# A two-layer graph and mixture-of-experts kernel: routed expert blocks of 128 slots in place of 256

## The chip, the cores and the metric

The kernel runs on one core of one Trainium2 chip. The metric is the device time of one execution in microseconds (us), as the median of several runs. All arithmetic of the stages discussed here is in f32.

## The reference, cut to what matters

The network has 6250 nodes of 256 features and 100,000 edges, and two layers. Each layer adds a graph part and a mixing part to `x`, then a feed-forward part. The change touches the feed-forward part of layer 0, a mixture of 8 experts of which each node uses its best 2:

```python
def _L0_ffn_ref(x, gamma, beta, Wr, br, W1, b1, W2, b2):      # E = 8, K = 2, D = 256, H = 512
    xn = (x - mu) * rsqrt(var + EPS) * gamma + beta
    logits = xn @ Wr + br
    top_vals, top_idx = top_k(logits, K)
    w_full = softmax(top_vals) spread over the chosen experts, zero elsewhere
    for e in range(E):
        h = gelu(xn @ W1[e] + b1[e])
        y = y + (h @ W2[e] + b2[e]) * w_full[..., e, None]
```

## The kernel before, in words

The nodes are padded to T = 49 tiles of P = 128 (NP = 6272). The kernel is a chain of stages, each a block of its own in which the engines meet only through semaphores, with a barrier at its end: edge tables, projections of layer 0, `layer0_graph_and_attention`, `layer0_routes`, `layer0_experts`, `layer1_projections`, `layer1_outputs`.

`layer0_routes` normalises every node, writes the rows to the DRAM table `xe_table`, picks two experts for each node and gives each of the 2 x 6272 (node, expert) pairs a place in a list of slots. The list is cut into blocks of `SLOTS = SUB * P` slots, and every block belongs to one expert; an expert's last block may be partly empty. The number of blocks is fixed when the kernel is built, so that any routing fits: `BLOCKS = 2 * NP // SLOTS + NEXP - 1`. It writes `block_expert` (one expert number per block) and `slot_token` (one node number per slot, 128 slots to a column, `SLOT_TILES` columns). The list of nodes per slot is built by one-hot comparisons on VectorE (lines 1167 to 1172) whose width is `SLOT_TILES`.

`layer0_experts` runs over all BLOCKS blocks, used or not, in straight-line code. For block i:

- GpSimd gathers `SUB` times 128 rows of `xe_table` by `slot_token` (line 1266), into one of four buffers.
- The Sync queue reads the expert's number and loads its two weight arrays, 514 KB (`w_1`, line 1248) and 640 KB (`w_2`, line 1249), into one of `WB = 4` buffers. The load of block i + 4 is issued when block i's result is ready, right after the write of that result to `y_table` (line 1254).
- TensorE transposes the rows (`turn`, line 1306), ScalarE copies them out with scale and shift (line 1274), TensorE computes the hidden layer with weights stationary and slots streaming (`up`, line 1316), ScalarE applies Gelu (line 1283), TensorE computes the output with hidden slots stationary and 256 columns of `w_2` streaming (`down`, line 1327), VectorE adds the bias (line 1295).

TensorE's order is written out by hand:

```python
turn(0)
for i in range(BLOCKS):
    up(i)
    if i + 1 < BLOCKS:
        turn(i + 1)
    if i:
        down(i - 1)
down(BLOCKS - 1)
```

`up(i)` waits for the copy of its transposed rows and for both weight arrays. `turn` waits for the gather. Hidden values, results and the PSUM tiles of `up` and `down` have two buffers each, so has the copied transposed input. The one PSUM tile of `turn` is shared by all blocks. Later `layer1_projections` gathers two rows of `y_table` for each node by `places` (98 gathers of 128 rows).

One f32 matmul of the code stands in the trace as two matmul instructions and two weight loads; a transpose stands as one.

Of the kernel before, what the change touches and what calls it, by code (L numbers as in the profile page):

```python
# [26 lines left out]
D = 256  # L27
# [10 lines left out]
HEADS = 8  # L38
FF = 1024
NEXP, HID = 8, 512  # L40
SUB = 2
SLOTS = SUB * P
BLOCKS = 2 * NP // SLOTS + NEXP - 1
SLOT_TILES = BLOCKS * SUB
WB = 4
# [38 lines left out]
def load_columns(eng, out, vector):  # L84

    return eng.dma_start(out, vector.rearrange("(c p) -> p c", p=P), allow_slow_non_contiguous=True)
# [1131 lines left out]
def layer0_experts(nc, g):  # L1218

    with ExitStack() as ctx:  # L1220
# [5 lines left out]
        w_1, w_2 = sb("d_w1", [P, WB, W1_ROW]), sb("d_w2", [P, WB, W2_ROW])  # L1226
        rows_in = sb("d_rows", [P, 4, SUB, D])
        xe_t = sb("d_xet", [P, 2, 2, SLOTS])
        hidden = sb("d_hidden", [P, 2, HC, SLOTS])
        y = sb("d_y", [P, 2, SUB, D])  # L1230
        turned_ps = bank("d_turn")
        up_ps = [[bank("d_up" + str(b) + n) for n in "ab"] for b in range(2)]
        down_ps = [bank("d_down0"), bank("d_down1")]
# [3 lines left out]
        y_out = [sem("d_y_out0"), sem("d_y_out1")]  # L1237
# [3 lines left out]
        @block.sync  # L1241
        def _(sp):
            load_columns(sp, gamma[:, :], g.w["L0_ffn_gamma"]).then_inc(s["weights"], 16)
            load_columns(sp, beta[:, :], g.w["L0_ffn_beta"]).then_inc(s["weights"], 16)

            def load(i):
                e = sp.value_load(g.block_expert[0:1, i:i + 1], min_val=0, max_val=NEXP - 1)
                sp.dma_start(w_1[:, i % WB, :], g.w["L0_ffn_up"][bass.ds(e * P, P), :]).then_inc(w_in[i % WB], 16)
                sp.dma_start(w_2[:, i % WB, :], g.w["L0_ffn_down"][bass.ds(e * P, P), :]).then_inc(w_in[i % WB], 16)
            for i in range(WB):  # L1250
                load(i)
            for i in range(BLOCKS):
                sp.wait_ge(s["y_ready"], i + 1)
                sp.dma_start(g.y_table[i * SLOTS:(i + 1) * SLOTS, :].rearrange("(r p) n -> p r n", p=P), y[:, i % 2, :, :]).then_inc(y_out[i % 2], 16)
                if i + WB < BLOCKS:
                    load(i + WB)
            for b in range(2):
                sp.wait_ge(y_out[b], 16 * (BLOCKS // 2))

        @block.gpsimd  # L1260
        def _(pool):
            for i in range(BLOCKS):
                if i >= 4:
                    pool.wait_ge(s["turned_done"], i - 3)
                for r in range(SUB):
                    pool.indirect_dma_start(rows_in[:, i % 4, r, :], None, g.xe_table[:, :],  # L1266
                                            bass.IndirectOffsetOnAxis(ap=g.slot_token[:, i * SUB + r:i * SUB + r + 1], axis=0)).then_inc(gathered[i % 4], 16)

# [20 lines left out]
        @block.vector  # L1289
        def _(dve):  # L1290
            for i in range(BLOCKS):
                dve.wait_ge(s["down_done"], i + 1)
                if i >= 2:
                    dve.wait_ge(y_out[i % 2], 16 * (i // 2))
                dve.tensor_tensor(y[:, i % 2, :, :], down_ps[i % 2][:, :].rearrange("p (r n) -> p r n", r=SUB),  # L1295
                                  w_2[:, i % WB, HC * D:HC * D + D].unsqueeze(1).broadcast_to([P, SUB, D]), ALU.add).then_inc(s["y_ready"], 1)

        @block.tensor
# [1123 lines left out]
```

## Time and profile before

| | |
|---|---|
| median of 3 runs | 4665.18 us (4664.5 to 4670.34) |
| the profiled execution's own time | 4670.79 us |
| its span, first to last instruction | 4669.0 us |
| TensorE busy (share of the span) | 3492.9 us (75%) |
| VectorE, GpSimd, ScalarE busy | 2822.6, 2519.9, 1446.4 us |
| `layer0_experts`, first weight load to the next stage | 1789 to 2217 us of the span |

In the rows below PE is TensorE's matmuls, PEld its weight loads (they overlap PE), DVE is VectorE, ACT ScalarE, POOL GpSimd and SPq the Sync engine's issuing of DMAs. In a timeline a line is: start in us, length in us, engine, line of the code, operation, output<-inputs, shape, count of instructions merged, and in brackets the idle time before them with what ended it. Spans of matmuls are modelled to their end and overlap each other: the distance between starts is the pace.

### The profile page before, as it was taken

The page shows a single profiled execution, that of the slowest core. Times are in us where ns is not written, and L with a number is a line of the kernel's source. Part 1 is how long each engine was busy: PE and PEld are TensorE (multiplying, and loading weights), DVE is VectorE, ACT ScalarE, POOL GpSimd, SP SyncE. Part 2 cuts the span into 40 slices and gives each one's busy share as a digit, 9 for nine tenths or more (in the row PEclk, how much of TensorE's full clock was granted, in tenths as well). Part 3 has the DMA queues.
Part 4 walks back from the last instruction along what each step waited for, and adds up shares of the span by engine and source line. Part 5 has one row for each costly group of instructions (what it writes and reads, how often), then busy time and mean ns, then how long its engine had stood idle before and what let it go on. Part 6 is the DMA issues. An engine that isn't in the chain of part 4 may idle for free. (4 is left out here: it accounts for less than half of the span.)

```text
span 4669.0 us, 65973 instructions
## 1 busy us (share of the span) xinstructions
PE 3492.9 (75%) x18715; PEld 2894.8 (62%) x18715; DVE 2822.6 (60%) x7961; ACT 1446.4 (31%) x3679; POOL 2519.9 (54%) x2788
## 2 busy tenths in 40 slices
PE   0396787787778767999368377777877777777777
PEld 0275666666666666888368366666666666666665
DVE  5454666566666553000665577777777777777775
ACT  0152111111111132333123344444444444444443
POOL 0004777777777602221530666666666676666662
PEclk9998999999999859999689677877778787777777
DMA  3103333333333314665334322222222222222221
GB/s 122 27 31 93 101 102 100 101 100 101 100 100 102 89 56 163 233 234 191 111 116 136 86 77 74 79 76 75 72 76 77 77 77 69 81 75 78 77 74 22
DMA packets 271845, 447.40 MB, mean 96 GB/s; under 512 B 50544, under 2 KB 193355, under 8 KB 271627
## 3 DMA queue, kind: packets, MB, share of 16 engines
q0 software_dynamic: 94752, 264.28, 20.4%
q1 hardware_dynamic: 176987, 181.84, 12.1%
q8 instruction: 50, 0.82, 0.1%
q14 instruction: 56, 0.46, 0.0%
HBM read 386.02 MB, written 66.36 MB: 97 GB/s over the span
## 5 line engine op out<-in xcount | busy, mean ns | idle before, releaser
L1785 POOL DMA_INDIRECT e_messages<-att_table,e_sources x882 | 866.5, 982 | 310.0 <-issue 264.9
L785 POOL DMA_INDIRECT b_messages<-sup_table,b_sources x882 | 854.7, 969 | 286.2 <-issue 225.7
L948 PE MATMUL b_agg<-b_messages,b_spread 128*128 128x256 f32 x1764 | 481.8, 442 | 191.6 <-DMA b_messages<-sup_table,b_sources 191.6
L948 PEld LDWEIGHTS b_agg<-b_messages,b_spread 128*128 128x128 f32 x1764 | 393.7, 226 | 279.7 <-issue 190.2
L2226 PE MATMUL e_aggps<-e_messages,e_spread 128*128 128x260 f32 x1764 | 474.0, 435 | 10.9 <-DVE e_messages L2030 10.9
L2226 PEld LDWEIGHTS e_aggps<-e_messages,e_spread 128*128 128x128 f32 x1764 | 383.6, 221 | 110.5 <-issue 27.9
L1768 POOL TENSOR_SCALAR e_rootin<-e_norm 128x1 f32<-128x1 f32 x147 | 220.1, 1497 | 309.8 <-ACT e_squares L1887 152.7
L1266 POOL DMA_INDIRECT d_rows<-xe_table,slot_token x112 | 105.9, 945 | 408.9 <-PE d_turn L1306 259.1
L845 DVE TENSOR_SCALAR b_spread<-node,e_dst,e_weight 128x128 f32<-128x128 f32 x882 | 235.7, 359 | 104.1 <-PE b_agg L948 74.7
L2029 DVE TENSOR_TENSOR e_messages<-e_messages,e_ex 128x2304 f32<-128x2304 f32 x98 | 250.3, 2554 | 50.0 <-ACT e_ex L1856 50.0
L1295 DVE TENSOR_TENSOR d_y<-d_down,d_w 128x512 f32<-128x512 f32 x56 | 38.8, 692 | 386.9 <-PE d_down L1327 386.9
L825 ACT COPY b_gathered<-b_agg 128x256 f32<-128x256 f32 x49 | 18.3, 372 | 723.4 <-PE b_agg L948 723.4
L1771 POOL TENSOR_TENSOR e_r<-e_rootin,e_exponent 128x1 f32<-128x1 f32 x147 | 193.9, 1319 | 26.9 <-POOL e_rootin L1768 26.9
L994 PE MATMUL b_up<-b_h1t,b_w 128*128 128x128 f32 x1568 | 188.1, 278 | 22.6 <-ACT b_h1t L830 22.6
L1327 PE MATMUL d_down<-d_w,d_hidden 128*128 128x256 f32 x896 | 202.5, 379 | 0.0
L994 PEld LDWEIGHTS b_up<-b_h1t,b_w 128*128 128x128 f32 x1568 | 178.7, 192 | 34.3 <-ACT b_h1t L830 34.3
L955 PE MATMUL b_down<-b_w,b_hidden 128*128 128x256 f32 x784 | 177.5, 379 | 1.7 <-ACT b_hidden L834 1.2
L1327 PEld LDWEIGHTS d_down<-d_w,d_hidden 128*128 128x128 f32 x896 | 166.0, 190 | 20.3
L1887 ACT ACTIVATE e_squares<-e_mixed 128x512 f32<-128x512 f32 x49 | 31.0, 632 | 454.1 <-DVE e_mixed L2072 454.1
L2067 DVE RECIPROCAL e_divisor<-e_divisor 128x512 f32<-128x512 f32 x49 | 164.3, 3353 | 3.6
L955 PEld LDWEIGHTS b_down<-b_w,b_hidden 128*128 128x128 f32 x784 | 145.2, 190 | 20.0 <-ACT b_hidden L834 1.4
L834 ACT ACTIVATE b_hidden<-b_up,b_b 128x128 f32<-128x128 f32 x392 | 112.0, 368 | 136.5 <-PE b_up L994 136.5
(441 smaller groups left out, 7895.5 us busy)
## 6 DMA issues: line engine op xcount, KB each, us to landing
d_w<-L_ffn_down SPq DMA_DIRECT2D x56, 640.0 KB, 5.0
d_w<-L_ffn_up SPq DMA_DIRECT2D x56, 514.0 KB, 3.8
conv<-c_conv SPq DMA_DIRECT2D x49, 384.0 KB, 2.8
e_conv<-conv SPq DMA_DIRECT2D x49, 384.0 KB
y_table<-d_y SPq DMA_DIRECT2D x56, 256.0 KB, 2.2
b_messages<-sup_table,b_sources POOLq DMA_INDIRECT x882
e_messages<-att_table,e_sources POOLq DMA_INDIRECT x882
att_table<-c_table SPq DMA_DIRECT2D x49, 134.0 KB, 2.0
```

The costliest lines, as they stand in the source:

```text
L785: pool.indirect_dma_start(messages[:, b, j, :], None, g.sup_table[:, :], bass.IndirectOffsetOnAxis(ap=sources[:, b, j:j + 1], axis=0)).the ...
L845: last = dve.tensor_scalar(spread[:, half, j, :], g.node[:, :], g.e_dst[:, e], g.e_weight[:, e], ALU.is_equal, ALU.mult)
L948: last = pe.matmul(agg_ps[:, 0:D], spread[:, half, j % HALF, :], messages[:, b, j, :], start=j == 0, stop=j == STEPS - 1)
L955: last = pe.matmul(down_ps[:, 0:D], hidden[:, c, :], w_2[:, c, :], start=c == 0, stop=c == FF // P - 1)
L994: last = pe.matmul(up_ps[u][:, (o % 4) * P:(o % 4 + 1) * P], w_1[:, c, o * P:(o + 1) * P], h1_t[:, c, :], start=c == 0, stop=c == 1)
L1327: last = pe.matmul(down_ps[i % 2][:, r * D:(r + 1) * D], hidden[:, i % 2, c, r * P:(r + 1) * P], w_2[:, i % WB, c * D:(c + 1) * D], start= ...
L1768: pool.tensor_scalar(root_in[:, :], x, low, None, op).then_inc(s[bounded], 1)
L1771: last = pool.tensor_tensor(out, root_in[:, :], exponent[:, :], ALU.pow)
L1785: pool.indirect_dma_start(messages[:, b, j, :], None, g.att_table[:, :], bass.IndirectOffsetOnAxis(ap=sources[:, b, j:j + 1], axis=0)).the ...
L2029: dve.tensor_tensor(features, features, e.rearrange("p (j h) -> p j h", h=4).unsqueeze(3).broadcast_to([P, HALF, 4, 64]), ALU.mult)
L2067: dve.reciprocal(divisor[:, :, :], divisor[:, :, :])
L2226: last = pe.matmul(agg_ps[:, 0:D + 4], spread[:, j, :], messages[:, b, j, 0:D + 4], start=j == 0, stop=j == STEPS - 1)
```

## The change

`SUB` becomes 1, so a block holds 128 slots. BLOCKS goes from 2 * 6272 // 256 + 7 = 56 to 2 * 6272 // 128 + 7 = 105, and the slots in all from 14,336 to 13,440 (SLOT_TILES from 112 to 105). Each block still loads its expert's full weights. Each block's input, hidden values, result and gather are half as large. Two lines follow from the odd number of blocks and from the half-used PSUM tile of `down`; WB, the buffer counts and every order of work stay as they are.

```diff
--- before.py
+++ after.py
@@ -38,7 +38,7 @@
 HEADS = 8
 FF = 1024
 NEXP, HID = 8, 512
-SUB = 2
+SUB = 1
 SLOTS = SUB * P
 BLOCKS = 2 * NP // SLOTS + NEXP - 1
 SLOT_TILES = BLOCKS * SUB
@@ -1255,7 +1255,7 @@
                 if i + WB < BLOCKS:
                     load(i + WB)
             for b in range(2):
-                sp.wait_ge(y_out[b], 16 * (BLOCKS // 2))
+                sp.wait_ge(y_out[b], 16 * ((BLOCKS - b + 1) // 2))
 
         @block.gpsimd
         def _(pool):
@@ -1292,7 +1292,7 @@
                 dve.wait_ge(s["down_done"], i + 1)
                 if i >= 2:
                     dve.wait_ge(y_out[i % 2], 16 * (i // 2))
-                dve.tensor_tensor(y[:, i % 2, :, :], down_ps[i % 2][:, :].rearrange("p (r n) -> p r n", r=SUB),
+                dve.tensor_tensor(y[:, i % 2, :, :], down_ps[i % 2][:, 0:SUB * D].rearrange("p (r n) -> p r n", r=SUB),
                                   w_2[:, i % WB, HC * D:HC * D + D].unsqueeze(1).broadcast_to([P, SUB, D]), ALU.add).then_inc(s["y_ready"], 1)
 
         @block.tensor
```

## Rows read from the trace of the kernel before

**Rows 1.** The page: busy time, slices and the last chain of the whole span.

```profile
PE 3492.9 (75%) x18715; PEld 2894.8 (62%) x18715; DVE 2822.6 (60%) x7961; ACT 1446.4 (31%) x3679; POOL 2519.9 (54%) x2788
...
DVE 11%; PE 10%; ACT 10%; POOL 7%; issue 5%; DVEq 2%; ACTq 0%; SPq 0%; DMA 0%; POOLq 0%
```

**Rows 2.** Busy time by stretch of the expert stage; columns in the second line.

```profile
core 0: us, PE busy (x) PEld busy (x) DVE busy (x) ACT busy (x) POOL busy (x), PEclk, DMA share, GB/s
1900.00:2000.00 100.00, 100.00 (x493) 88.08 (x492) 9.69 (x14) 35.06 (x82) 24.57 (x26) 1.00 0.68 230
```

**Rows 3.** Timeline of TensorE's matmuls, one block and the next, expert stage.

```profile
1907.68 1.89 PE L1316 MATMUL d_up1a<-d_xet,d_w 128*128 128x256 f32 x8
...
1911.14 0.60 PE L1306 MATMUL d_turn<-ident,d_rows 128*128 128x128 f32 x4
1911.57 3.62 PE L1327 MATMUL d_down<-d_w,d_hidden 128*128 128x256 f32 x16
1915.03 1.89 PE L1316 MATMUL d_up0a<-d_xet,d_w 128*128 128x256 f32 x8
```

**Rows 4.** Timeline of the other engines and queues beside that block.

```profile
1909.73 1.29 SPq L1248 DMA_DIRECT2D d_w<-L_ffn_up  x1
...
1911.34 0.84 ACT L1283 ACTIVATE d_hidden<-d_up1b,d_w 128x256 f32<-128x256 f32 x2 [0.89 <-PE d_up1b L1316]
...
1912.07 1.03 ACT L1274 ACTIVATE d_xet<-d_turn,d_beta,d_gamma 128x256 f32<-128x256 f32 x2
...
1914.82 1.70 PEld L1316 LDWEIGHTS d_up0a<-d_xet,d_w 128*128 128x128 f32 x8
...
1915.23 0.69 DVE L1295 TENSOR_TENSOR d_y<-d_down,d_w 128x512 f32<-128x512 f32 x1 [6.65 <-PE d_down L1327]
...
1917.61 0.33 SPq L1249 DMA_DIRECT2D d_w<-L_ffn_down  x1
```

**Rows 5.** Timeline of the attention stage, where 128 columns are streamed.

```profile
1214.95 0.42 DVE L878 TENSOR_TENSOR b_total<-b_down,b_row 128x256 f32<-128x256 f32 x1 [2.46 <-PE b_down L955]
...
1215.59 3.65 PEld L994 LDWEIGHTS b_up<-b_h1t,b_w 128*128 128x128 f32 x32 [0.70 <-ACT b_h1t L830]
...
1215.59 3.84 PE L994 MATMUL b_up<-b_h1t,b_w 128*128 128x128 f32 x32 [0.46 <-ACT b_h1t L830]
...
1217.68 1.14 ACT L834 ACTIVATE b_hidden<-b_up,b_b 128x128 f32<-128x128 f32 x4 [2.14 <-PE b_up L994]
```

**Rows 6.** DMA queues (packets, MB, share of 16 engines), issues, 1900 to 2100 us.

```profile
q1 hardware_dynamic: 15120, 38.99, 57.5%
q0 software_dynamic: 2658, 7.25, 10.5%
...
d_w<-L_ffn_down SPq DMA_DIRECT2D x27, 640.0 KB, 5.0
```

**Rows 7.** DMA queues and issues, 2195 to 2217 us, results only.

```profile
q1 hardware_dynamic: 1088, 1.05, 14.0%
...
y_table<-d_y SPq DMA_DIRECT2D x4, 256.0 KB, 2.2
```

**Rows 8.** Windows view of the first 15 us of weight loads.

```profile
1791.00:1806.00 15.00, 8.33 (x30) 6.59 (x31) 0.00 (x0) 4.90 (x9) 9.07 (x10) 0.67 1.00 389
```

**Rows 9.** Groups by line, with shapes, in the routing stage.

```profile
L1082 ACT ACTIVATE r_xet<-r_turn,r_beta,r_gamma 128x128 f32<-128x128 f32 x38 | 15.3, 453 | 7.0 <-PE r_turn L1190 7.0
...
L1172 DVE TENSOR_TENSOR r_colsof<-r_colsof,r_token 128x784 f32<-128x784 f32 x14 | 13.7, 976 | 1.0
...
L1146 DVE TENSOR_REDUCE r_whiche<-r_which 128x56 f32<-128x448 f32 x1 | 0.6, 614 | 0.0
```

**Rows 10.** Timeline of the stage's start.

```profile
1789.65 0.35 SPq L1249 DMA_DIRECT2D d_w<-L_ffn_down  x1
...
1795.09 1.11 PE L1306 MATMUL d_turn<-ident,d_rows 128*128 128x128 f32 x4 [8.26 <-DMA d_rows<-xe_table,slot_token]
...
1797.38 3.78 PE L1316 MATMUL d_up0a<-d_xet,d_w 128*128 128x256 f32 x8 [1.18 <-ACT d_xet L1274]
```

## The prediction

> **What bounds the kernel now.** I read the page first. TensorE is the busiest engine at 75% of the span, and the chain that ended last is spread over DVE, PE, ACT and POOL with no line that dominates [rows 1]. Such a page says nothing about one stage, so I went on to the windows of the stage that changes. There TensorE is busy all of the time, at the full granted clock of 1.00 (2.4 GHz), while VectorE is at 10%, ScalarE at 35%, GpSimd at 25% and the 16 DMA engines at 0.68 [rows 2]. The timeline shows what fills TensorE: in one block `up` starts at 1907.68, `turn` at 1911.14, `down` at 1911.57 and the next `up` at 1915.03, so 16 matmuls, 4 transposes and 16 matmuls take 3.46 + 0.43 + 3.46 = 7.35 us [rows 3]. 56 blocks take 56 x 7.345 = 411.3 us. Nothing in front of TensorE is late: the copy of the next input ends at 1913.10, 1.7 us before the weight load of the next `up` [rows 4]. The reader should see that the stage costs what its streamed columns cost, and that DMA is the second resource, a third free.
>
> **TensorE's part.** `down` and `up` stream 256 columns at 3.46 / 16 = 0.216 us [rows 3]. With 128 slots `down` keeps this form and does half of it: 8 x 0.216 = 1.73 us. `up` keeps its 16 matmuls and 16 weight loads, but each streams 128 columns. If the weight load set the pace, nothing would be saved. The attention stage has this very form: 32 weight loads take 3.65 us, each lasting 0.19, so they start every (3.65 - 0.19) / 31 = 0.112 us [rows 5]. So the loads keep up with half the columns, and `up` takes 16 x 0.112 = 1.79 us. `turn` has 2 transposes in place of 4: 2 x 0.108 = 0.22 us. The block takes 3.74 us and 105 of them 392.7 us: 18.6 us less than now. The whole of it is the 6.25% fewer slots, less 0.004 us of overhead at each short matmul.
>
> **ScalarE's part.** After the last matmul of `up` starts, TensorE has 0.11 + 0.22 + 1.73 = 2.06 us of its own work before the next `up`. In that time the matmul must end (0.28), ScalarE does two Gelus (four take 1.14, so a pair about 0.64 [rows 5]) and two copies, at most 2 x 0.453 = 0.91 [rows 9], with some 0.04 to start [rows 4]: 1.87 us. I take this as hidden, with only 0.2 us to spare; if every block were late by 0.1, it would cost 10.5 us.
>
> **The gather and the write of results.** GpSimd issues 105 gathers in place of 112, four buffers ahead, at a quarter of its time [rows 2]; free. The write of y(i) takes 2.2 us to land [rows 7] and is needed two blocks, 7.5 us, later; free.
>
> **The weights, bytes.** The two arrays are 1154 KB, 1.182 MB, for every block, whatever its slots. 56 loads become 105: 58 MB more. Per new block there are also 0.131 MB of gather and 0.131 MB of result, 1.444 MB in all. What the DMA engines give when they are never idle is seen when four blocks are loaded at once: 389 GB/s over 15 us, share 1.00 [rows 8]. That is 3.71 us per block, a hair under TensorE's 3.74. The other bound comes from the busy shares of the steady stage. Its 200 us hold 27.2 blocks; the hardware queue is busy 57.5%, 4.22 us of 16 engines per block, the software queue 10.5%, 0.77 us [rows 6]. One 256 KB result costs 0.14 x 22 / 4 = 0.77 us [rows 7], so the weights cost 3.45, and a new block 3.45 + 0.385 + 0.385 = 4.22 us. The same packets cost 14% more there than under full load. I take the lower value, since the new stage will be loaded nearly as densely as those 15 us; 4.22 stays as the upper bound.
>
> The Trainium skill (DMA: Bandwidth & Descriptors, Specifications) puts the HBM limit of one core at about 358 GB/s. An estimate by it is 1.444 MB / 358 GB/s = 4.03 us per block, 423.5 us for the stage. The 389 GB/s of this trace, mostly weights read from HBM and held for 15 us, speaks against such a ceiling here.
>
> **The weights, latency.** This is the new wait. Load(i + 4) is issued when y(i) is ready and `up(i + 4)` needs it. Counted from the weight load that opens `up(i + 2)` (1914.82): VectorE starts 0.41 later, takes 0.69 now and 0.42 at half the width ([rows 4], [rows 5]), `w_2` is issued 1.69 after it ends (1915.92 to 1917.61), lands 5.0 later [rows 6], and TensorE wakes in about 0.1: 7.62 us. Now two blocks, 14.7 us, lie over this; then two blocks are 7.48. So the cover is gone. But the delay is not paid in full: from `up(i + 4)` to the end of `down(i + 4)`, where the next load starts, TensorE needs two blocks of its own time. Four blocks take 7.62 + 7.48 = 15.10 us, or 3.775 each. Behind the waiting `up` stand `turn(i + 5)` and `down(i + 3)` on TensorE's queue, and for these wait ScalarE, VectorE and, through y, the next load itself: the loop closes. A landing longer by 1 us costs 0.25 us per block. Landings are 5.0 in the median with the DMA engines one third idle; at 3.7 to 3.8 us a block they are hardly ever idle, and one issue in some stretches takes 1.29 in place of 0.33 [rows 4]. I take 5.25 us as the mean: (7.87 + 7.48) / 4 = 3.84 us per block, 402.9 for 105, **-8.4 us**. Bounds: 3.74 (weights never late) and 4.22.
>
> **Outside the loop.** At the start the first `turn` now waits for a second gather until 1795.09, and `up` starts at 1797.38 [rows 10]. With one gather it starts when `w_2` has landed, by the median 1789.65 + 5.0 = 1794.7: -2.7 us (bounds 0 and -2.7). In the routing stage, 28 one-hot operations lose 49 of their 784 elements, at about 1 ns each -1.3 us; two operations over the table of blocks grow by 392 elements, +0.8, and small ones by 0.1 [rows 9]: -0.4. At the end the last VectorE pass is shorter by 0.3. Sum **-3.4 us**.
>
> **Total.** -8.4 - 3.4 = -11.8 us. The profiled execution, 4670.8 us (span 4669.0 and 1.8 around it), would become 4659.0. The median shown is 5.6 lower than that execution; from 4665.2 I forecast 4653.4, given as 4653.
>
> **The rivals.**
>
> 1. *TensorE alone sets the pace.* Transfers now share the engines with half-size gathers and results, and land in less than 4.9 us. 3.74 to 3.79 us per block: -22 to -17 us, 4643 to 4648. For it: the 5.0 us were measured beside full-size gathers and results [rows 6]. Against it: both resources are above 97% busy.
>
> 2. *Two nearly equal paces spoil each other.* DMA needs 3.71 us, TensorE 3.74, with two loads in flight at most; any late landing is lost to both. 3.86 to 4.03 us per block, landings of 5.4 to 6: -9 to +9, 4656 to 4674, no measurable change (0.2% of this kernel is 9.3 us, about what its measurement can tell).
>
> 3. *A ceiling on HBM traffic* below the 389 GB/s, as a steady limit on reads with writes mixed in: 4.03 us per block, +11.9 - 3.4 = +8.5, 4674. Against it: the 15 us at 389. Those held no writes of results, which is what is left for it. This is the page's rule named above.
>
> 4. *Slower: the DMA engines become the bound at today's cost per packet.* Place: the weight queue, 4.22 us per block, 443.1 in the stage, +31.8 - 3.4 = +28.4, 4694. It decides from 4.04 us per block up. For it: 4.22 is measured in this very stage with these transfers side by side, and short bursts behind gaps may stay as inefficient. Against it: under full load the same packets moved 14% faster.
>
> That the change does less than it says is excluded: all 105 blocks run and load whatever the routing is.
>
> **Chances.** Rival 1: 0.18. The forecast (3.79 to 3.86 us): 0.30. Rival 2: 0.20. Rival 3: 0.07, most of it inside 0.2%. Rival 4 with all above 4.04: 0.25. So faster 0.48, within 0.2% 0.25, slower 0.27. The range reaches from rival 1's end, 4641, to rival 4's price, 4694; outside it I leave about 0.15. The forecast's own range is 4648 to 4656.
>
> **What the profile would show.** The expert stage's windows at a DMA share of 0.95 or more and 370 GB/s or more; TensorE busy 96 to 98% there, still at clock 1.00, with short gaps ended by a DMA of `d_w` at the weight load of `up`; starts of short matmuls 0.112 us apart; landings of `d_w` near 5.25 us from issue. Gaps ended by ScalarE's copy would show the ScalarE step wrong. A block of 3.74 us and no gaps means rival 1; a GB/s stuck near 358 rival 3; a share of 1.00 with under 350 GB/s rival 4. What would make the forecast wrong above all is the landing time under load, of which this trace holds only the idle third and the full queue.

## The result: 1.0% slower, and the profile after

The kernel with blocks of 128 slots takes 4715.57 us in the median of 4 runs (4708.11 to 4720.86), against 4666.84 us for the kernel before (4 runs): a ratio of 1.0103, with a 95% interval of 1.0085 to 1.012. That is +48.7 us where -12 was forecast, and outside the range of 4641 to 4694. The profiled execution took 4708.11 us, its span is 4706.3.

I read the same views as before the change. On the page TensorE's busy time has hardly moved, against [rows 1], while the span is 37.3 us longer.

```profile
PE 3490.2 (74%) x19429; PEld 2901.4 (62%) x19429; DVE 2829.0 (60%) x8010; ACT 1506.4 (32%) x3973; POOL 2516.2 (53%) x2781
```

Next the windows of the expert stage (TensorE, its weight loads, VectorE, ScalarE, GpSimd, then the granted clock, the DMA share and GB/s); they answer to [rows 2]:

```profile
1900.00:2000.00 100.00, 89.75 (x605) 80.72 (x606) 9.97 (x24) 44.91 (x138) 21.74 (x23) 1.00 0.95 335
2000.00:2100.00 100.00, 88.67 (x597) 79.32 (x595) 9.37 (x23) 44.91 (x138) 21.73 (x23) 1.00 0.95 333
```

TensorE is idle for 11% of the time where it was never idle before, at the same full clock. The DMA engines are at 0.95, yet they move only 334 GB/s, where the forecast wanted 370 or more. The queue view of the same 200 us answers to [rows 6] and, with the landing of the result, to [rows 7]:

```profile
q1 hardware_dynamic: 19900, 60.48, 85.6%
q0 software_dynamic: 2208, 6.03, 8.6%
...
d_w<-L_ffn_down SPq DMA_DIRECT2D x46, 640.0 KB, 6.7
...
y_table<-d_y SPq DMA_DIRECT2D x46, 128.0 KB, 4.7
```

`w_2` lands 6.7 us after its issue, where 5.0 was measured before and 5.25 assumed. The timeline shows what that does to TensorE and answers to [rows 3] and [rows 4]:

```profile
1950.91 0.81 ACT L1274 ACTIVATE d_xet<-d_turn,d_beta,d_gamma 128x128 f32<-128x128 f32 x2
1951.93 1.08 PEld L1316 LDWEIGHTS d_up1a<-d_xet,d_w 128*128 128x128 f32 x8
1952.14 1.05 PE L1316 MATMUL d_up1a<-d_xet,d_w 128*128 128x128 f32 x8
1952.34 0.42 DVE L1295 TENSOR_TENSOR d_y<-d_down,d_w 128x256 f32<-128x256 f32 x1 [3.42 <-PE d_down L1327]
...
1953.03 1.06 PE L1316 MATMUL d_up1b<-d_xet,d_w 128*128 128x128 f32 x8
...
1953.92 0.38 PE L1306 MATMUL d_turn<-ident,d_rows 128*128 128x128 f32 x2
1954.14 1.89 PE L1327 MATMUL d_down<-d_w,d_hidden 128*128 128x256 f32 x8
1954.39 0.34 SPq L1249 DMA_DIRECT2D d_w<-L_ffn_down  x1
...
1956.07 0.42 DVE L1295 TENSOR_TENSOR d_y<-d_down,d_w 128x256 f32<-128x256 f32 x1 [3.31 <-PE d_down L1327]
...
1957.14 0.97 PEld L1316 LDWEIGHTS d_up0a<-d_xet,d_w 128*128 128x128 f32 x8 [1.51 <-issue]
```

The block that starts at 1951.93 runs without a gap: `up` 1.78 us, `turn` 0.22, then `down`; VectorE's next pass comes 3.73 us after its last. The block after it waits 1.51 us at the first weight load of `up`, the instruction behind the wait for the weights. The input copy had ended at 1955.45 (it starts at 1954.64 and takes 0.81), so it was not that. The landings of the same trace agree: of the 79 blocks between the first and the last eighth, 70 start their `up` within 0.2 us of the landing of their `w_2`, 0.07 us after it in the mean. Before the change every `w_2` of those blocks had landed at least 5.1 us before its `up`.

For the comparisons below I use two figures of each profile. *Stage* is the time from the first gather of the expert stage to the first DMA of the next stage. *Pace* is the mean distance between VectorE's passes (one per block) without the first and the last eighth of the blocks. Before: stage 429.3 us, pace 7.346. After: 475.5 and 4.384. The stage grew by 46.2 us, close to the 48.7 of the medians. The remainder of the kernel after this stage, with the same code, took from 2437.5 to 2457.1 us in the 14 profiles, which is noise in every total; it is 10.0 us shorter in the profile after than in the one before, so the two spans differ by only 37.3. Stage and pace come from one profile of each kernel.

### The profile page after: what moved, and what is told of

The parts are those of the page before. It is cut to its first block and busy times, and to the rows that moved or that the text cites. A ratio compares the mean times of both kernels' runs of the same rounds, so it can differ in the third digit from the quotient of the medians.

```text
span 4706.3 us, 68423 instructions
## 1 busy us (share of the span) xinstructions
PE 3490.2 (74%) x19429; PEld 2901.4 (62%) x19429; DVE 2829.0 (60%) x8010; ACT 1506.4 (32%) x3973; POOL 2516.2 (53%) x2781
## 3 DMA queue, kind: packets, MB, share of 16 engines
q1 hardware_dynamic: 190987, 238.84, 15.4%
## 5 line engine op out<-in xcount | busy, mean ns | idle before, releaser
L1295 DVE TENSOR_TENSOR d_y<-d_down,d_w 128x256 f32<-128x256 f32 x105 | 44.6, 425 | 427.9 <-PE d_down L1327 427.9
L1327 PEld LDWEIGHTS d_down<-d_w,d_hidden 128*128 128x128 f32 x840 | 151.6, 190 | 16.3
L1585 PEld LDWEIGHTS c_conv<-c_pairt,c_wconv 128*128 128x128 f32 x1176 | 153.1, 208 | 4.7
```

The lines of the kernel that those rows point to most:

```text
L1327: last = pe.matmul(down_ps[i % 2][:, r * D:(r + 1) * D], hidden[:, i % 2, c, r * P:(r + 1) * P], w_2[:, i % WB, c * D:(c + 1) * D], start= ...
```

## The experiments

Two theories stood at first. LOOP: the time lies in the chain from the end of a block through the issue and landing of a load to the `up` that needs it. RATE: the DMA engines cannot move more than 333 GB/s of this mix. RATE is what the profile suggests at first sight, with a share of 0.95.

| run | change, and to which kernel | ratio to the kernel before (95%) | stage | pace | `w_2` landing |
|---|---|---|---|---|---|
| before | 256 slots, 4 buffers | | 429.3 | 7.346 | 5.0 |
| after | 128 slots, 4 buffers | 1.0103 (1.0085 to 1.012) | 475.5 | 4.384 | 6.7 |
| a1_wb8 | after, 8 buffers | 0.9979 (0.9968 to 0.999) | 412.7 | 3.732 | 7.3 |
| a2_fixed_weights | after, first 4 loads only | 0.9973 (0.9959 to 0.9986) | 407.5 | 3.732 | - |
| a3_early_w1 | after, first array earlier | 1.0019 (1.0009 to 1.003) | 434.4 | 3.988 | 5.9 |
| a4_before_2x | before, loads doubled | 1.0017 (1.0002 to 1.0032) | 432.9 | 7.346 | 6.4 |
| b1_wb5 | after, 5 buffers | 0.9961 (0.9949 to 0.9973) | 406.7 | 3.732 | 7.4 |
| b2_wb3 | after, 3 buffers | 1.0498 (1.0475 to 1.0521) | 653.2 | 6.047 | 5.2 |
| b3_before_wb3 | before, 3 buffers | 1.0048 (1.0032 to 1.0065) | 449.5 | 7.727 | 4.9 |
| b4_load_first | after, loads ahead of result | 1.0163 (1.0143 to 1.0184) | 503.9 | 4.681 | 7.0 |
| c1_hoist | after, expert read sooner | 1.0088 (1.0066 to 1.011) | 459.8 | 4.257 | 7.1 |
| c2_load_first_y3 | b4 with 3 result buffers | 1.0102 (1.0072 to 1.0132) | 467.5 | 4.332 | 7.1 |
| c3_no_gather | after, gathers left out | 1.0062 (1.0044 to 1.008) | 451.8 | 4.195 | 6.2 |
| c4_before_wb5 | before, 5 buffers | 0.9998 (0.9988 to 1.0007) | 429.4 | 7.346 | 5.0 |

Stage, pace and landing are in us; the landing is the median of 1900 to 2100 us.

**Eight weight buffers.**

```diff
-WB = 4
+WB = 8
```

> Blocks of 128 slots with 8 weight buffers in place of 4 (WB = 8), nothing else. Theory LOOP: the stage is late because a load is issued only about two blocks ahead of its use and lands 6.7 to 7 us later; with eight buffers it is issued six blocks ahead, the landing time drops out and the stage falls to TensorE's 3.74 us or the 3.71 us that 389 GB/s give: about 3.8 us a block, 4650 to 4660 us in all. Theory RATE: the 16 DMA engines move this mix of loads, gathers and results no faster than the 333 GB/s seen at a share of 0.95; at best the missing 5% is won back, 4.1 to 4.3 us a block, 4690 to 4715 us. Theory CEILING (358 GB/s of HBM traffic): 4.03 us a block, about 4680 us.

Measured: pace 3.732, ratio 0.9979. The window of a1_wb8:

```profile
1900.00:2100.00 200.00, 200.00 (x1393) 188.86 (x1393) 22.88 (x54) 104.67 (x322) 51.02 (x54) 1.00 1.02 388
```

TensorE is never idle and the same engines move 388 GB/s of the same mix. RATE is refuted: 334 GB/s was what the loop asked for, not what the engines can give. So is a ceiling at 358 GB/s. Eight buffers have a price at the start, where eight blocks are loaded at once: the landing of a result there takes up to 15.4 us, and VectorE waits for it 6 times, 26.6 us in all. The stage is 6.0 us longer than with five buffers at the same pace.

**No reloading of weights.**

```diff
-                if i + WB < BLOCKS:
-                    load(i + WB)
...
-                pe.wait_ge(w_in[i % WB], 32 * (i // WB + 1))
+                pe.wait_ge(w_in[i % WB], 32)
```

> Blocks of 128 slots, but only the first four blocks' weights are loaded and all later blocks use the buffers as they are: 101 of 105 weight loads are left out, so the computed layer-0 expert outputs are those of other weights. Every theory of the weights expects TensorE's pace of 3.74 us a block, 392.7 us for 105 blocks, and a total of 4643 to 4648 us. If the time stays above 4660 the lateness is not of the weights but of ScalarE's copy or of overhead in more, smaller blocks.

Measured: the same pace of 3.732 at 71 GB/s. TensorE's own time is therefore 3.73 us a block, and ScalarE's copy is hidden. The median, 4653.55 us, is 5.5 us above the expected 4643 to 4648, while the stage is 21.8 us shorter than before, as the sum of TensorE's part and the start would have it. The profiled execution took 4648.03; what made the others longer is not shown.

**The first array earlier.**

```diff
+            def load_1_early(i):
+                if i + WB < BLOCKS:
+                    sp.wait_ge(s["hidden_ready"], 2 * i + 2)
+                    load_1(i + WB)
...
             for i in range(BLOCKS):
+                load_1_early(i + 1)
                 sp.wait_ge(s["y_ready"], i + 1)
```

Where `load` stood, after the write of the result, the loop now loads the second array alone.

> Blocks of 128 slots, four buffers, but the first weight array of block i + 4 is loaded as soon as the hidden values of block i are computed, about one block (4 us) earlier than the result of block i; the second array as before. Theory LOOP: the second array has less in front of it and lands 1 to 1.5 us sooner, a quarter to a third of that is won per block: 0.3 us x 105 = 25 to 40 us, 4675 to 4690. Theory RATE: the same bytes at the same rate, 4700 to 4715.

Measured: 4675.54 us, within the expected range, and 0.40 us a block less than after (0.3 was expected). The bytes are the same, only their order in time differs.

**The kernel before with doubled loads.**

```diff
                 sp.dma_start(w_2[:, i % WB, :], ...).then_inc(w_in[i % WB], 16)
+                sp.dma_start(w_1x[:, i % WB, :], ...).then_inc(w_in[i % WB], 16)
+                sp.dma_start(w_2x[:, i % WB, :], ...).then_inc(w_in[i % WB], 16)
...
-                pe.wait_ge(w_in[i % WB], 32 * (i // WB + 1))
+                pe.wait_ge(w_in[i % WB], 64 * (i // WB + 1))
```

> The kernel before (256 slots, 56 blocks) with every weight array loaded twice, the second time into buffers that nobody reads: 2.89 MB a block, long look-ahead of two blocks (14.7 us). Theory LOOP: the engines reach 389 GB/s when asked early, 7.42 us a block, +4 us, about 4670. Theory CEILING: 8.07 us, +40, about 4707. Theory RATE at 333 GB/s: 8.67 us, +74, about 4741.

Measured: pace unchanged at 7.346, stage +3.6 us. Window and landings of a4_before_2x:

```profile
1900.00:2100.00 200.00, 200.00 (x982) 176.15 (x981) 18.68 (x27) 70.75 (x164) 52.37 (x56) 1.00 1.01 394
```

```profile
d_w<-L_ffn_down SPq DMA_DIRECT2D x27, 640.0 KB, 6.4
d_w2x<-L_ffn_down SPq DMA_DIRECT2D x27, 640.0 KB, 9.5
```

The bytes that the change adds, and more (66 MB against 58), cost nothing per block in large blocks: with 7.35 us of work each there is time for a landing of 9.5. The first `w_2`, with the same load ahead of it as before, now lands after 6.4 us in place of 5.0, at a share of 1.01 in place of 0.68.

**Five and three buffers, 128 slots.** The edit is `WB = 5` and `WB = 3`.

> Blocks of 128 slots with 5 weight buffers in place of 4. Theory LOOP says that a load's way (2.6 us from the end of a block to its issue, L to land) plus two blocks of TensorE's own time must fit into WB blocks: (2.6 + L + 7.48) / 5. L would have to pass 8.6 us to be late, and eight buffers showed 7.3: so 3.74 us a block as with eight, a stage of 405 to 413 us, 4650 to 4662 us in all. Theory SPOIL (DMA's 3.71 and TensorE's 3.74 us are too near each other, only a deep queue keeps both busy): 3.85 to 4.0 us a block, 4670 to 4685.

> Blocks of 128 slots with 3 weight buffers. Theory LOOP with the landing of an unhurried queue (5.0 us, since at this pace the DMA engines are a third idle, as before the change): (2.6 + 5.0 + 7.48) / 3 = 5.03 us a block, stage about 540 us, about 4785 us. If the landing stays at the 6.7 us of the changed kernel whatever the load: 5.6 us, stage about 600, about 4845 us.

Measured: with five buffers the pace is 3.732 and the ratio 0.9961, 4649.2 us, the fastest kernel of the study. SPOIL is refuted by its window:

```profile
1900.00:2100.00 200.00, 200.00 (x1399) 189.18 (x1398) 22.94 (x54) 104.12 (x322) 50.06 (x53) 1.00 1.01 388
```

With three the pace is 6.047, not 5.03, though the landing was the expected 5.2. The miss is in my formula, and the timeline of b2_wb3 shows it:

```profile
1953.17 0.42 DVE L1295 TENSOR_TENSOR d_y<-d_down,d_w 128x256 f32<-128x256 f32 x1 [7.21 <-PE d_down L1327]
1953.22 0.97 PEld L1316 LDWEIGHTS d_up0a<-d_xet,d_w 128*128 128x128 f32 x8 [0.49 <-issue]
...
1955.57 0.34 SPq L1249 DMA_DIRECT2D d_w<-L_ffn_down  x1
...
1957.26 0.42 DVE L1295 TENSOR_TENSOR d_y<-d_down,d_w 128x256 f32<-128x256 f32 x1 [3.66 <-PE d_down L1327]
...
1960.56 1.37 PEld L1316 LDWEIGHTS d_up1a<-d_xet,d_w 128*128 128x128 f32 x8 [3.74 <-issue]
...
1962.02 1.91 PE L1316 MATMUL d_up1b<-d_xet,d_w 128*128 128x128 f32 x8
```

The `up` at 1953.22 is followed by one `turn` and the `down` of the block before, whose result VectorE takes at 1957.26. That result frees the next buffer. So from an `up` to the issue of a load lies one block of TensorE's time, not two. Write x for the way of a load, from the end of `down(i)` to the start of `up(i + WB)` (to VectorE 0.41, its pass, to the issue of `w_2`, landing, and 0.1 to start TensorE), and p for TensorE's time of a block. `down(i)` ends p after `up(i + 1)` starts, so `up(i + WB)` starts x + p after `up(i + 1)`: WB - 1 blocks take x + p. I call this RING. For the changed kernel x = 0.41 + 0.42 + 1.7 + 6.7 to 6.8 + 0.1 = 9.3 to 9.4 us, and (9.4 + 3.73) / 3 = 4.38, the measured pace. With three buffers x = 7.8 and (7.8 + 3.73) / 2 = 5.8. Part of the rest to 6.05 is the clock, which fell (last section): from the start of an `up` to VectorE's pass over the block before it is 4.56 us in the mean there, against 4.07 in the changed kernel, and half of these 0.49 us is 0.25 a block. With five, x = 10.0 would allow a pace of 3.4, so TensorE decides.

**The kernel before with three and with five buffers.**

> The kernel before (256 slots) with 3 weight buffers in place of 4. Theory LOOP: VectorE's pass is 0.27 us longer, so (2.9 + 5.0 + 14.7) / 3 = 7.53 us against TensorE's 7.35: +0.18 x 56 = +10 us, about 4679. If the look-ahead has nothing to do with it: no change, 4668.

> The kernel before (256 slots) with five weight buffers, as a control. Theory RING: its three blocks of 7.35 us cover the 7.9 + 7.35 us already with four buffers, so no change, 4665 to 4672; the gain of five buffers with 128 slots is then that of the smaller blocks.

Measured: three buffers cost +20.2 us of stage, twice the +10 expected by LOOP. RING gives (7.8 + 7.35) / 2 = 7.57, +13 us; of the measured 7.73, 0.16 a block is over. The formula above takes medians of landings; with the mean, 5.11 in place of 4.9, it gives some 7.67, and only 32 of the 42 middle blocks start right after a landing. The rest is not explained. Five buffers change nothing (stage 429.4 against 429.3), so the fifth buffer alone gives nothing; the gain of b1_wb5 over the kernel before is that of smaller blocks once it is there.

**Loads ahead of the result.**

```diff
                 sp.wait_ge(s["y_ready"], i + 1)
-                sp.dma_start(g.y_table[...], y[:, i % 2, :, :]).then_inc(y_out[i % 2], 16)
                 if i + WB < BLOCKS:
                     load(i + WB)
+                sp.dma_start(g.y_table[...], y[:, i % 2, :, :]).then_inc(y_out[i % 2], 16)
```

> The changed kernel with four buffers, in which the Sync queue issues the next block's loads ahead of the write of the result. The issue comes 0.4 us earlier and 0.13 MB no longer stand in front of it. Theory LOOP: 0.4 to 0.8 us less of a load's way, a quarter of it per block, 0.1 to 0.2 us x 105 = 11 to 21 us less than the changed kernel, 4695 to 4705. If the rate of the engines alone counts: 4715.

Measured: 30 us slower than after in place of 11 to 21 faster. The waits of b4_load_first name the cause (us in total, times, longest):

```profile
DVE d_y L1295 <- DMA y_table<-d_y: 168.2, 39, 6.2
```

```profile
y_table<-d_y SPq DMA_DIRECT2D x43, 128.0 KB, 7.2
```

In the changed kernel VectorE never waits for that DMA. Behind 1.18 MB of loads the result lands after 7.2 us in place of 4.7, and two result buffers form a ring of their own: VectorE's 0.42, 1.64 to the issue, 7.2 to land and 0.1 to start VectorE again are some 9.36 us for two blocks, 4.68 each; measured 4.68. The same edit with three result buffers (`y` and `y_out` by `i % 3`) tests this:

> Loads issued ahead of the write of the result, as in the run that became slower, but with three result buffers in place of two. If the slowness there came from VectorE's wait for the result's landing of 7.2 us (two blocks had to cover it), three buffers take it away: by theory RING the load's way is then 0.4 us shorter by issue and up to 0.4 by what stands in front, 0.13 to 0.27 us a block less than the changed kernel: 4687 to 4702. If the order itself is bad for the loads, it stays at 4745.

Measured: pace 4.332, and VectorE's waits are again all for `down`, so the wait for the result was the cause. The total of 4716.23 lies above the expected 4687 to 4702: `w_2` lands after 7.1, and RING gives (0.41 + 0.42 + 1.26 + 7.1 + 0.1 + 3.73) / 3 = 4.34. What the earlier issue won, the longer landing took back, all but 0.05 us a block.

**The expert's number read sooner.**

```diff
             for i in range(BLOCKS):
+                if i + WB < BLOCKS:
+                    e = sp.value_load(g.block_expert[0:1, i + WB:i + WB + 1], ...)
                 sp.wait_ge(s["y_ready"], i + 1)
```

> The changed kernel with four buffers; the Sync queue reads the expert's number of block i + 4 into a register ahead of its wait for the result of block i, so both loads are issued 0.5 to 0.6 us sooner after that result. Theory RING, from the runs so far: up(i + 4) waits for its load, the load for the end of down(i), and down(i) ends one block of TensorE's time after up(i + 1) starts; so three blocks take the load's way x plus 3.74 us, and 4.38 us a block means x = 9.4 us. 0.55 us less of x gives 0.18 us a block, 19 us less than the changed kernel, 4696; if landings grow as the loads come denser, only 5 to 15 us less. Theory RATE (the engines' rate alone): 4715.

Measured: 4708.9 us, 6.7 less than after and within the expected 5 to 15, though the intervals of the two totals overlap. The profile has 0.127 us a block less, 15.7 us of stage. Part of the 0.18 came back as a landing of 7.1.

**No gathers.** Only `range(4)` is gathered, and `turn` waits for the first gather of its buffer.

> The changed kernel with four buffers, with the gathers of all blocks after the first four left out (later blocks use the rows of the first four, so the expert outputs are those of other rows): 0.13 MB of 1.44 a block less on the DMA engines, the way of a load untouched. Theory QUEUE (a load lands late because the engines still have the transfers before it): landing shorter by 0.35 us or more, 0.12 to 0.25 us a block, 4690 to 4703. If a landing depends on the load's own packets only: 4715.

Measured: 4694.0 us, the landing is 6.2 and the pace 4.195, 0.19 us less, within what QUEUE expected. RING: (0.41 + 0.42 + 1.7 + 6.2 + 0.1 + 3.73) / 3 = 4.19.

```profile
d_w<-L_ffn_down SPq DMA_DIRECT2D x48, 640.0 KB, 6.2
```

In this kernel a load's landing depends on the other transfers on the engines.

## Why the prediction was wrong

**TensorE's part: right.** 3.74 us a block forecast, 3.73 measured wherever the weights were in time (a1, a2, b1).

**ScalarE's copy, the gather, the write: right.** The copy ends at 1951.72 and the weight load starts at 1951.93, so 0.2 us to spare, as forecast. The write lands after 4.7 us and not 2.2, but VectorE's waits are all for `down`.

**The engines' rate: right as what they can give, not as what they gave here.** 389 GB/s was read from 15 us of [rows 8] and held for 200 us (388 in a1 and b1, 394 in a4). In the changed kernel the profile has 334 where 370 or more was forecast, and the engines were busy 0.95 x 200 / 46 = 4.13 us for each block, near the 4.22 that the prediction set aside and not the 3.71 that it took. The Trainium skill (DMA: Bandwidth & Descriptors, Specifications) gives about 358 GB/s as the HBM limit of a core. Three runs here moved more, with one core running, and the measurement decides.

**The weights, latency: this step failed, in two of its terms.** The mechanism was the named one: the cover is gone and the load's way closes a loop. But, first, the loop was counted with two blocks of TensorE's time over four, (x + 7.48) / 4. The two blocks from `up(i + 4)` to the end of `down(i + 4)` are not both TensorE's work: `up(i + 5)` stands between them and waits for its own load. The tighter ring is (x + 3.74) / 3. At the forecast's own landing of 5.25 it gives (7.87 + 3.74) / 3 = 3.87 us in place of 3.84, and each further microsecond of landing costs 0.33 in place of 0.25. Second, the landing was taken as 5.25 us; it measured 6.7. This is the larger miss: with it the forecast's own formula gives (7.62 + 1.7 + 7.48) / 4 = 4.20, and the ring 4.35 to 4.38, or +0.5 us x 105 over the forecast. A median measured while the engines were a third idle was carried to a stage that was to keep them at 97%, and I allowed a quarter of a microsecond for that. The saturated start of the kernel before could have warned. Its first four `w_2`, issued 1789 to 1801 us, landed after 5.2, 7.5, 10.1 and 11.8 us; the view has their median:

```profile
d_w<-L_ffn_down SPq DMA_DIRECT2D x4, 640.0 KB, 8.8
```

That the landing grows with the load is shown (c3_no_gather). Why it came to 6.7 us here and not another value stays open.

**The bound of 4.22 us was no bound.** It was the engines' busy time per block. A ring of landings is not limited by it, and the measured pace lies above it.

**Outside the loop.** Forecast -3.4 us. The stage's start (first gather to first `up`) went from 9.31 to 8.94 us in these two profiles, -0.4 in place of -2.7: one gather did land sooner, but `up` then waited 5.4 us for `w_2` (compare [rows 10]):

```profile
1790.63 0.35 SPq L1249 DMA_DIRECT2D d_w<-L_ffn_down  x1
...
1791.92 0.69 PE L1306 MATMUL d_turn<-ident,d_rows 128*128 128x128 f32 x2 [4.10 <-DMA d_rows<-xe_table,slot_token]
...
1798.00 2.04 PE L1316 MATMUL d_up0a<-d_xet,d_w 128*128 128x128 f32 x8 [5.39 <-DMA d_w<-L_ffn_down]
```

It landed 7.2 us after its issue, where 5.0 was assumed. But this differs from one execution to the next: with the same code at the start b4_load_first, c1_hoist, c2_load_first_y3 and c3_no_gather have landings of 5.1 to 6.0 us and starts of 6.80 to 7.68, that is -1.6 to -2.5. The last VectorE pass is 0.27 us shorter, as forecast, and from its end to the next stage it takes another 0.6 less; the routing stage's -0.4 is below what the profiles can tell.

**The rivals.** Rival 4 had the sign, a DMA share near 1.00 and, with 4.13 us, nearly the busy time per block, but its mechanism, the engines as the bound at their cost per packet, is refuted by five buffers. Rival 1 is what b1_wb5 makes true. Rival 2 did not happen: DMA's 3.71 and TensorE's 3.73 lived together at 100% of both once a fifth buffer let loads be issued a block earlier. Rival 3 is refuted. The range's lower end, 4641, is called rival 1's, which stands at 4643; nothing hangs on it.

## What to carry to other kernels

Halving a block halves the time that each prefetched buffer covers, while the way of its load does not shrink, and here grew: with B buffers and this order of work, B - 1 blocks must hold the load's way and one block of work, and one buffer more was worth 66 us here where none was needed before. Take the landing time from a stretch that is as loaded as the new stage will be, and do not read a DMA share of 0.95 as a bandwidth bound before a deeper prefetch has been tried. Moving a transfer behind others lengthens its landing, so look who waits for it.

## What the runs showed of the hardware

- Landings of `w_2` are longer where the engines are fuller: 4.9 to 5.2 us at shares of 0.65 to 0.70, 6.2 at 0.92, 6.7 at 0.95, 7.3 and 7.4 at 1.02 and 1.01. The share alone does not fix them: 7.0 at 0.91 in b4_load_first, 7.1 at 0.96 and 0.95 in c1_hoist and c2_load_first_y3, 6.4 at 1.01 in a4_before_2x, and 5.9 at 0.99 in a3_early_w1, where `w_1` is issued earlier.
- The same bytes keep the engines busy longer where these are less loaded. Share per GB/s is 0.95 / 334 = 0.00284 after the change and 0.68 / 232 = 0.00293 before, against 1.01 / 388 = 0.0026 with five buffers. So behind a share of 0.95 lay 16% more rate (334 to 388 GB/s), most of it in shorter busy time for the same bytes. What in a packet takes the longer is not shown.
- In b2_wb3 TensorE waits up to 4.1 us before an `up` and is busy 145 of 200 us, and the granted clock is 0.90 in their mean, between the levels of 2.4 and 1.2 GHz: the second half of an `up`, at 1962.02, takes 1.91 us for 8 matmuls, where the one at 1953.03 in the changed kernel takes 1.06. So a late load cost more there than its wait. In the changed kernel, with waits of 2.6 us at most in the same 200 us and TensorE busy 178 of them, the clock is 1.00.
